# A selective scan with a routed mixture of experts: a tile's transposition moved by two steps, padding rows left unwritten, and the first decay moved ahead of a copy

## The chip, the core and the metric

The kernel runs on one core of one Trainium2 chip. The core has a matrix engine (TensorE, PE in the profile; its weight loads stand apart as PEld), a vector engine (VectorE, DVE), a scalar engine for activations (ScalarE, ACT), a general engine (GpSimd, POOL) and a sequencer that issues transfers (SyncE, SP). Each runs its own list of instructions in order; semaphores tie them together. Transfers between memory and the core run on 16 DMA engines that all queues share. The metric is the device time of one execution in microseconds (us), the median of several.

## What is computed

One sequence of 4096 tokens with 512 channels, in 32-bit floats. First a selective scan with a residual, then a mixture of 8 experts, two per token, with a residual:

```python
x = x + scan(layernorm(x))
x = x + moe(layernorm(x))
# scan: x_dbl = x @ x_proj_w.T; delta_r (128), B (16), C (16) are its parts
delta = softplus(delta_r @ dt_proj_w.T + dt_proj_b);  A = -exp(A_log)
h_t = exp(delta_t * A) * h_(t-1) + (delta_t * u_t) * B_t     # 512 channels x 16 states
y_t = sum_n h_t[:, n] * C_t[n] + u_t * D
# moe: x normalized by its root mean square, times router_scale / sqrt(512)
logits = x_norm @ router_logits;  the two largest of 8 choose the experts, weights = softmax over these two
out = sum over the two experts of weight * scale_e * ((gelu(x @ gate_e) * (x @ up_e)) @ down_e)
```

## The kernel before

**Scan.** The tokens come in 8 chunks of 512. A chunk has 64 scan steps, one for each of 16 states and 4 blocks of 128 channels, so there are 512 steps `st`. In step `st`, ACT makes the decay `exp(delta * a)` (`decay`, L846, into one of two PSUM banks), POOL the drive `delta * u * B` (`drive`, L633, into one of 8 buffers `dbu`), and DVE scans over the 512 tokens (`scan`, L1008). B of one state, copied to all partitions, is a row of `brep`: it is written to memory (`store_b`) and read back broadcast (`spread_b`), but for the very first state, which TensorE spreads itself. PE transposes each finished state five steps later (`transpose_h`, L1282, two banks), and DVE (`accumulate`, L1024, six steps later) adds it, weighted by C, into `x1`; in the first chunks part of this adding is done by ACT and PE instead. The next chunk's normalization and projections are spread over the same steps by fixed step numbers (`prologue`), and so is the routing of the chunk before (`epilogue`).

**Experts.** POOL scatters each chunk's routed rows, 2084 bytes each, into `sorted_rows` in memory, one region per expert (`send_rows`, L617, 128 rows at a time). 71 tiles of 128 such rows go through the experts. A tile takes 64 gate and up matmuls (`gate_up`, L1348) and 8 wide down matmuls (`down`, L1361) on PE. Its rows are loaded by SP (`load_rows`), transposed on PE and copied to `xT` by ACT (`transpose_rows`, L1333; `copy_xT`, L892) while the scan runs, and by DVE alone (`turn_rows`, L1043) once it is over. SP loads its weights: 2 MB for gate and up (`w_gu`, double-buffered; L521) and two halves of 512 KB for down (L538). POOL adds the weighted results into the output (`add_tile`, L662). A chunk's rows leave tiles partly filled: only after the last chunk are the tails padded. For that DVE writes, for each expert, the 128 slots behind its last row into `pad_slot` (in `table`, L1103), and POOL scatters 128 padding rows there (L718), eight times; tiles of the last batch are loaded after these writes.

**Order.** Every engine's list is written out by the step numbers. `piece_step` spreads the pieces of the tiles over the steps from `FIRST_SLOT` (164) on, by a table of how much PE has left over in a step; a last entry, `(-1, ROWS_T)`, puts the transposition of tile 0, which has no tile ahead of it. The copy to `xT` stands one step after the transposition. PSUM banks 4 to 7 are handed out by a rule in the order of use (`take_turn`). Since each engine works in order, an instruction that waits holds up all that stand behind it on its engine.

**Start.** Before the first step ACT makes the first chunk's four softplus blocks (`softplus_1`: three activations, `softplus_2`: one), copies B of the first state (`brep`), copies the rows of B that go to memory (`copy_b`, L814), and makes the decays of steps 0 and 1 in between; DVE turns each softplus into `delta` and `du` (`first_drive`, L1135 and L1137). On DVE the second `first_drive` stands ahead of the first scan.

```python
softplus_2(0, 0)
full(ac, "b", 0)
nc.scalar.copy(brep[:, 0], ring_bank("b", 0)[:]).then_inc(free("b", 0), 1)
copy_b(0)
softplus_1(0, 1)
softplus_2(0, 1)
ac.wait_ge(S["a_ready"], 1)
for k in range(2, KB):
    decay(k - 2)
    softplus_1(0, k)
    softplus_2(0, k)
```

## Time and profile before

| | |
|---|---|
| median of 3 runs | 1423.49 us (1423.46 to 1424.77) |
| the profiled execution, own time | 1425.42 us |
| its span, first to last instruction | 1423.7 us |
| PE busy | 1272.0 us (89%) |
| DVE busy | 1163.8 us (82%) |
| POOL busy | 997.0 us (70%) |
| ACT busy | 924.6 us (65%) |
| TensorE clock granted, mean | 0.968 |
| read from and written to memory | 284.36 MB, 47.00 MB |

The scan takes the first 1090 us or so, with DVE the busiest engine beside PE; in the rest only tiles are left, and PE is busy nearly all the time. The time outside the span is 1.7 us. In the rows below, an instruction's idle time is that of its engine just before it, and the arrow names what ended it.

### The profile page before, as it was taken

The numbers are of one execution on the slowest core, as the hardware profiler recorded it, in microseconds if no ns is written. First come the engines' busy times: TensorE is split into PE (matmuls) and PEld (weight loads), VectorE is DVE, ScalarE is ACT, GpSimd is POOL, SyncE is SP. The second block draws the span as 40 slices with busy tenths as digits, with TensorE's granted clock in tenths as the row PEclk, the third lists the DMA queues.
The fourth block names the chain that finished last, engine by engine and source line by source line (L and its number), as shares of the span: only waits on it lengthen the run. The fifth ranks groups of instructions, "written<-read, shape, count | busy, mean of one in ns | idle before, by whom it ended". The sixth has DMA issues, their size and how long they took to land. (4 is left out here: it accounts for less than half of the span.)

```text
span 1423.7 us, 26014 instructions
## 1 busy us (share of the span) xinstructions
PE 1272.0 (89%) x8278; PEld 974.3 (68%) x8278; DVE 1163.8 (82%) x1866; ACT 924.6 (65%) x1549; POOL 997.0 (70%) x890
## 2 busy tenths in 40 slices
PE   4588679667999999999999999999989979999996
PEld 2345345436778777867786778778767768878874
DVE  2998998899999999999999999999998635455450
ACT  4778678755896789578957895778554423333332
POOL 5998979877997899799969996999681511111111
PEclk9899899878999999999999999999999989999998
DMA  3111131236687888888878887878886999999995
GB/s 97 63 37 55 58 113 32 83 107 207 224 280 251 284 275 286 250 277 283 282 251 281 274 283 258 277 243 290 284 279 202 330 348 348 351 345 356 342 342 130
DMA packets 153480, 333.06 MB, mean 234 GB/s; under 512 B 32448, under 2 KB 32960, under 8 KB 153344
## 3 DMA queue, kind: packets, MB, share of 16 engines
q1 hardware_dynamic: 137280, 293.31, 59.3%
q0 software_dynamic: 16064, 38.09, 11.7%
q8 instruction: 66, 1.08, 0.3%
q14 instruction: 70, 0.57, 0.1%
HBM read 284.36 MB, written 47.00 MB: 233 GB/s over the span
## 5 line engine op out<-in xcount | busy, mean ns | idle before, releaser
L633 POOL TENSOR_TENSOR dbu<-du,brep 128x512 f32<-128x512 f32 x512 | 673.8, 1478 | 70.5 <-DVE h L1008 54.8
L1008 DVE TENSOR_TENSOR_SCAN h<-bank,state,dbu 128x512 f32<-128x512 f32 x512 | 647.4, 1274 | 41.9 <-ACT bank L846 40.0
L1348 PEld LDWEIGHTS bank<-xT,w_gu 128*128 128x128 f32 x4544 | 535.6, 193 | 46.5 <-issue 46.5
L1348 PE MATMUL bank<-xT,w_gu 128*128 128x128 f32 x4544 | 553.4, 276 | 7.6 <-issue 7.6
L846 ACT ACTIVATE bank<-delta,a_neg 128x512 f32<-128x512 f32 x512 | 350.8, 687 | 240.7 <-DVE h L1008 238.5
L1282 PEld LDWEIGHTS bank<-ident,h 128*128 128x128 f32 x2048 | 244.0, 146 | 238.0 <-DVE x L1024 96.7
L1282 PE MATMUL bank<-ident,h 128*128 128x128 f32 x2048 | 325.6, 285 | 89.6 <-DVE x L1024 66.0
L1024 DVE SCALAR_TENSOR_TENSOR x<-bank,ct,x 128x512 f32<-128x512 f32 x440 | 320.2, 728 | 11.4 <-PE bank L1282 10.7
L662 POOL DMA_INDIRECT out<-ysb,aux x71 | 112.4, 1583 | 249.5 <-ACT ysb L907 206.2
L1361 PE MATMUL bank<-w_down,act 128*128 128x512 f32 x432 | 208.1, 594 | 1.5 <-issue 0.8
L1130 DVE TENSOR_TENSOR act<-act,bank 128x512 f32<-128x512 f32 x71 | 48.4, 681 | 143.3 <-PE bank L1348 143.3
L907 ACT ACTIVATE ysb<-bank,aux 128x512 f32<-128x512 f32 x71 | 48.2, 679 | 151.7 <-PE bank L1361 135.8
L1043 DVE STREAM_TRANSPOSE xT<-xt 32x128 f32<-32x128 f32 x416 | 125.7, 302 | 9.2 <-DMA xt<-sorted_rows 3.8
L1361 PEld LDWEIGHTS bank<-w_down,act 128*128 128x128 f32 x432 | 71.6, 191 | 41.1 <-issue 40.2
L901 ACT ACT_TABLE_LOAD x71 | 91.1, 1283 | 1.3
L895 ACT ACT_TABLE_LOAD x71 | 91.1, 1283 | 1.3
L617 POOL DMA_INDIRECT sorted_rows<-rows,slot x64 | 64.5, 1008 | 34.8 <-DVE slot L1087 24.6
L1292 PE MATMUL bank<-xt,ident 128*128 128x512 f32 x144 | 81.4, 649 | 0.0
L899 ACT ACTIVATE act<-bank 128x512 f32<-128x512 f32 x71 | 42.4, 597 | 48.8 <-PE bank L1348 48.3
L1361 PE MATMUL bank<-delta,act 128*128 128x512 f32 x136 | 62.1, 593 | 0.0
L860 ACT ACTIVATE xt<-bank,ct 128x512 f32<-128x512 f32 x72 | 48.4, 673 | 4.0 <-PE bank L1282 3.8
L637 POOL TENSOR_TENSOR delta<-delta,zabs 128x512 f32<-128x512 f32 x28 | 39.8, 1423 | 3.0 <-ACT zabs L838 3.0
(156 smaller groups left out, 967.2 us busy)
## 6 DMA issues: line engine op xcount, KB each, us to landing
w_gu<-expert_weights SPq DMA_DIRECT2D x71, 2048.0 KB, 9.6
w_down<-expert_weights SPq DMA_DIRECT2D x108, 512.0 KB, 8.5
brep<-b_rows SPq DMA_DIRECT2D x127, 256.0 KB, 6.3
xt<-sorted_rows SPq DMA_DIRECT2D x71, 256.0 KB, 7.2
delta<-expert_weights SPq DMA_DIRECT2D x34, 512.0 KB, 10.9
x_in<-x SPq DMA_DIRECT2D x8, 1024.0 KB, 5.8
out<-x SPq DMA_DIRECT2D x8, 1024.0 KB, 12.8
aux<-sorted_rows SPq DMA_DIRECT2D x142, 0.5 KB, 6.1
```

What stands on the lines that cost most here:

```text
L633: gp.tensor_tensor(dbu[:, st % BR], du[:, c % 2, k], brep[:, m % BRR], ALU.mult).then_inc(S["dbu_ready"], 1)
L662: gp.indirect_dma_start(out=out, out_offset=bass.IndirectOffsetOnAxis(ap=aux[:, g % AUXR, 0:1].bitcast(I32), axis=0), in_=ysb[:, g % 2], i ...
L846: nc.scalar.activation(da[st % DAR][:], delta[:, c % 2, k], ACT.Exp, scale=a_neg[:, k, n:n + 1])\
L895: nc.scalar.preload_act_table_set("gelu_apprx_tanh_and_others")
L901: nc.scalar.preload_act_table_set("natural_log_exp_and_others")
L1008: V.tensor_tensor_scan(h[:, m % HG, k], da[st % DAR][:], dbu[:, st % BR], state[:, n, k:k + 1], ALU.mult, ALU.add).then_inc(S["scan_done"], 1)
L1024: V.scalar_tensor_tensor(x1[:, c % 2, t], hT[q % HTR][:], ct[:, c % 2, t, n:n + 1], x1[:, c % 2, t], ALU.mult, ALU.add).then_inc(S["acc_do ...
L1043: last = V.transpose(xT[j * SQ:(j + 1) * SQ, g % 2, :, i * SQ:(i + 1) * SQ], by_square[i * SQ:(i + 1) * SQ, j])
L1282: last = nc.tensor.transpose(hT[q % HTR][:, k * P:(k + 1) * P], h[:, m % HG, k, t * P:(t + 1) * P], ident[:])
L1292: last = nc.tensor.matmul(ring_bank("y", c, t)[:], ident[:], xt[:, t], start=n == 0, stop=n == states(c) - 1)
L1348: last = nc.tensor.matmul(ring_bank(what, g)[:, j * P:(j + 1) * P], w_gu[:, g % 2, k, half * H + j * P:half * H + (j + 1) * P], xT[:, g % ...
L1361: last = nc.tensor.matmul(ring_bank("o", g)[:], act[:, g % 2, k, :], down_w[b][:, k, :], start=k == 0, stop=k == KB - 1)
```

## The change

Three edits, independent of each other.

- `piece_step[(-1, ROWS_T)]` goes from step 161 to step 163: tile 0's transposition on PE stands two steps later, its copy on ACT too (step 164, from 162).
- `pad_slot` is worked out by a new function `pads` after the last table rather than ahead of it, in five instructions instead of one. Slots beyond the end of an expert's last tile get 67584 (`NOWHERE`) added, which is beyond the tensor; the eight scatters get a bound and leave such rows out. Of the 128 padding rows of an expert those stay that fill its last tile.
- At the start ACT makes the second softplus block's first half ahead of the `brep` copy, then the decay of step 0, the block's second half, and only then `copy_b`.

```diff
--- before.py
+++ after.py
@@ -33,6 +33,7 @@
     SCAN_STEPS = NC * UNITS
 
     REGION = T + P
+    NOWHERE = 2 * E * REGION
     TAG = DM
     WCOL = DM + 1
     ROW = DM + 1 + E
@@ -136,6 +137,8 @@
 
         cnt = sb("cnt", [P, E])
         pad_slot = sb("pad_slot", [P, E], I32)
+        tiles_i = sb("tiles_i", [P, E], I32)
+        beyond = sb("beyond", [P, E])
         t_i = sb("t_i", [1, E], I32)
         left = sb("left", [1, E])
         done = sb("done", [1, E])
@@ -297,7 +300,7 @@
 
 
         per_chunk = sum(room(s) for s in range(UNITS))
-        piece_step = {(-1, ROWS_T): FIRST_SLOT - 3}
+        piece_step = {(-1, ROWS_T): FIRST_SLOT - 1}
         st, held, begun = FIRST_SLOT, 0.0, 0
         for g in range(TILES + 1):
             for r in (range(PIECES) if g != TILES - 1 else LAST_ORDER):
@@ -717,7 +720,8 @@
                         for e in range(E):
                             gp.indirect_dma_start(out=sorted_rows,
                                                   out_offset=bass.IndirectOffsetOnAxis(ap=pad_slot[:, e:e + 1], axis=0),
-                                                  in_=pad_rows[:], in_offset=None).then_inc(S["pads_placed"], 16)
+                                                  in_=pad_rows[:], in_offset=None, bounds_check=E * REGION + P - 1,
+                                                  oob_is_err=False).then_inc(S["pads_placed"], 16)
                 c, s = prologue(st)
                 if c is not None:
                     if s == (GP_R_SOON if c in SOON else GP_R):
@@ -919,14 +923,16 @@
             softplus_1(0, 0)
             copy_cb(0)
             softplus_2(0, 0)
+            softplus_1(0, 1)
             full(ac, "b", 0)
             nc.scalar.copy(brep[:, 0], ring_bank("b", 0)[:]).then_inc(free("b", 0), 1)
+            ac.wait_ge(S["a_ready"], 1)
+            decay(0)
+            softplus_2(0, 1)
             copy_b(0)
-            softplus_1(0, 1)
-            softplus_2(0, 1)
-            ac.wait_ge(S["a_ready"], 1)
             for k in range(2, KB):
-                decay(k - 2)
+                if k > 2:
+                    decay(k - 2)
                 softplus_1(0, k)
                 softplus_2(0, k)
             copy_ct(0)
@@ -1033,6 +1039,14 @@
             def per_token(v):
                 return v.unsqueeze(2).broadcast_to([P, TB, E])
 
+            def pads():
+
+                own.link(V.tensor_scalar(tiles_i[:], cnt[:], float(P - 1), None, ALU.add))
+                own.link(V.tensor_scalar(tiles_i[:], tiles_i[:], P.bit_length() - 1, None, ALU.arith_shift_right))
+                own.link(V.scalar_tensor_tensor(beyond[:], tiles_i[:], float(P), cnt[:], ALU.mult, ALU.subtract))
+                own.link(V.tensor_scalar(beyond[:], beyond[:], pid[:], float(NOWHERE), ALU.is_le, ALU.mult))
+                V.scalar_tensor_tensor(pad_slot[:], region_next[:], pid[:], beyond[:], ALU.add, ALU.add).then_inc(S["pad_ready"], 1)
+
             def turn_rows(g):
 
                 dv.wait_ge(xt_in[g % XTR], (g // XTR + 1) * 16)
@@ -1098,9 +1112,6 @@
                 def per_tile(a):
                     return a.unsqueeze(1).broadcast_to([1, q, E])
 
-                if b == LAST:
-                    own.so_far()
-                    V.tensor_scalar(pad_slot[:], region_next[:], pid[:], None, ALU.add).then_inc(S["pad_ready"], 1)
                 own.link(V.tensor_scalar(t_i[:], cnt[0:1, :], float(P - 1) if b == LAST else 0.0, None, ALU.add))
                 own.link(V.tensor_scalar(t_i[:], t_i[:], P.bit_length() - 1, None, ALU.arith_shift_right))
                 own.link(V.tensor_tensor(left[:], t_i[:], done[:], ALU.subtract))
@@ -1188,6 +1199,8 @@
                         places(c)
                     if s == at["dv_table"] and c >= 1:
                         table(c)
+                        if c == LAST:
+                            pads()
                 if st in turn_at:
                     turn_rows(turn_at[st])
                 if st in range(X_STATS[2] + 1, X_STATS[2] + 1 + TB):
```

On ACT, at the start of the program, the rows from the first block's second half (`zabs<-zabs`, exp_z_ready) on, before; L829 to L834 are `softplus_1`, L838 `softplus_2`, L846 `decay`, L814 `copy_b`:

```order
L838 ACTIVATE zabs<-zabs 128x512 [waits exp_z_ready]
L923 COPY brep<-bank5 128x512 [waits ring_full1]
L814 COPY pad_rows<-bank6 16x512 [waits x1_stored,rows_out,ring_full2]
L829 ACTIVATE zabs<-bank4,bdt 128x512 [waits ring_full0]
L831 ACTIVATE delta<-bank4,bdt 128x512
L834 ACTIVATE zabs<-zabs 128x512 [waits z_ready]
L838 ACTIVATE zabs<-zabs 128x512 [waits exp_z_ready]
L846 ACTIVATE bank0<-delta,a_neg 128x512 [waits delta_ready,a_ready]
L829 ACTIVATE zabs<-bank7,bdt 128x512 [waits delta_ready,ring_full3]
```

The same stretch now:

```order
L842 ACTIVATE zabs<-zabs 128x512 [waits exp_z_ready]
L833 ACTIVATE zabs<-bank4,bdt 128x512 [waits ring_full0]
L835 ACTIVATE delta<-bank4,bdt 128x512
L838 ACTIVATE zabs<-zabs 128x512 [waits z_ready]
L928 COPY brep<-bank5 128x512 [waits ring_full1]
L850 ACTIVATE bank0<-delta,a_neg 128x512 [waits delta_ready,a_ready]
L842 ACTIVATE zabs<-zabs 128x512 [waits exp_z_ready]
L818 COPY pad_rows<-bank6 16x512 [waits x1_stored,rows_out,ring_full2]
L833 ACTIVATE zabs<-bank7,bdt 128x512 [waits delta_ready,ring_full3]
```

The decay of step 0 (bank0) moved from eighth to sixth place, `copy_b` (pad_rows) from third to eighth; between the block's Abs, Relu and Exp and its last half two other instructions now stand.

On PE, steps 161 to 164 of the program, before; `h` is `transpose_h`, `xn` belongs to the next chunk's prologue, `xt` is `transpose_rows`, `xT,w_gu` the first `gate_up`:

```order
L1221 MATMUL bank5<-ident,xn 128x128 [waits ring_free1]
L1221 MATMUL bank5<-ident,xn 128x128 x3
L1333 MATMUL bank6<-ident,xt 128x128 [waits ring_free2,xt_in0]
L1333 MATMUL bank6<-ident,xt 128x128 x3
L1282 MATMUL bank3<-ident,h 128x128 [waits acc_done]
L1282 MATMUL bank3<-ident,h 128x128 x3
L1282 MATMUL bank2<-ident,h 128x128 [waits acc_done]
L1282 MATMUL bank2<-ident,h 128x128 x3
L1221 MATMUL bank7<-ident,xn 128x128 [waits ring_free3]
L1221 MATMUL bank7<-ident,xn 128x128 x3
L1282 MATMUL bank3<-ident,h 128x128 [waits acc_done]
L1282 MATMUL bank3<-ident,h 128x128 x3
L1348 MATMUL bank4<-xT,w_gu 128x128 [waits ring_free2,w_gu_in0,ring_free0]
```

The same stretch now:

```order
L1234 MATMUL bank5<-ident,xn 128x128 [waits ring_free1]
L1234 MATMUL bank5<-ident,xn 128x128 x3
L1295 MATMUL bank3<-ident,h 128x128 [waits acc_done]
L1295 MATMUL bank3<-ident,h 128x128 x3
L1295 MATMUL bank2<-ident,h 128x128 [waits acc_done]
L1295 MATMUL bank2<-ident,h 128x128 x3
L1234 MATMUL bank6<-ident,xn 128x128 [waits ring_free2]
L1234 MATMUL bank6<-ident,xn 128x128 x3
L1346 MATMUL bank7<-ident,xt 128x128 [waits ring_free3,xt_in0]
L1346 MATMUL bank7<-ident,xt 128x128 x3
L1295 MATMUL bank3<-ident,h 128x128 [waits acc_done]
L1295 MATMUL bank3<-ident,h 128x128 x3
L1361 MATMUL bank4<-xT,w_gu 128x128 [waits ring_free3,w_gu_in0,ring_free0]
```

The transposition of `xt` moved behind two transpositions of the scan's state and one of `xn`; it and that of `xn` swapped banks 6 and 7. The first `gate_up` stands where it stood.

On DVE, the end of the last table and what follows it, now; before, one `TENSOR_SCALAR pad_slot<-region_next,pid` stood ahead of the table's first row:

```order
L1130 TENSOR_SCALAR e_f<-e_f 1x22
L1131 TENSOR_TENSOR t_row<-jt,e_f 1x22 [waits vec_own]
L1044 TENSOR_SCALAR tiles_i<-cnt 128x8
L1045 TENSOR_SCALAR tiles_i<-tiles_i 128x8 [waits vec_own]
L1046 SCALAR_TENSOR_TENSOR beyond<-tiles_i,cnt 128x8 [waits vec_own]
L1047 TENSOR_SCALAR beyond<-beyond,pid 128x8 [waits vec_own]
L1048 SCALAR_TENSOR_TENSOR pad_slot<-region_next,pid,beyond 128x8 [waits vec_own]
L1141 TENSOR_TENSOR act<-act,bank4 128x512 [waits ring_free3,ring_full0]
L1057 STREAM_TRANSPOSE xT<-xt 32x4x32 [waits ring_full0,xt_in0]
```

The product for a tile (`act<-act`) and the transposition of a tile's rows (`xT<-xt`) now stand behind five more instructions here.

## Rows read from the trace of the kernel before

**Rows 1.** The chain that ended last: start us, duration us, what.

```profile
1143.73 7.58 issue
1151.31 9.83 PE bank L1348 x64
...
1164.58 7.14 PE bank L1348 x64
```

**Rows 2.** Timeline of ACT, start: start, duration, engine, line, operation, [idle before <-releaser].

```profile
28.53 0.59 ACT L923 COPY brep<-bank 128x512 f32<-128x512 f32 x1 [0.69 <-PE bank L1257]
29.49 0.58 ACT L814 COPY pad_rows<-bank 16x512 f32<-16x512 f32 x1 [0.38 <-PE bank L1251]
29.97 0.68 ACT L829 ACTIVATE zabs<-bank,bdt 128x512 f32<-128x512 f32 x1
...
31.77 0.63 ACT L838 ACTIVATE zabs<-zabs 128x512 f32<-128x512 f32 x1
...
32.92 0.67 ACT L829 ACTIVATE zabs<-bank,bdt 128x512 f32<-128x512 f32 x1
```

**Rows 3.** Timeline of DVE, the first scan.

```profile
33.77 1.28 DVE L1008 TENSOR_TENSOR_SCAN h<-bank,state,dbu 128x512 f32<-128x512 f32 x1
```

**Rows 4.** DMA issues between 31.6 and 32.03 us: KB each, us to landing.

```profile
brep<-b_rows SPq DMA_DIRECT2D x1, 256.0 KB, 5.3
```

**Rows 5.** Timeline of POOL, from the fourth drive on.

```profile
39.82 27.10 POOL L633 TENSOR_TENSOR dbu<-du,brep 128x512 f32<-128x512 f32 x22 [1.67 <-DVE du L1137]
```

**Rows 6.** Timeline of PE, steps 161 to 170.

```profile
333.53 1.11 PE L1333 MATMUL bank<-ident,xt 128*128 128x128 f32 x4 [3.11 <-DMA xt<-sorted_rows]
...
337.56 1.95 PE L1348 MATMUL bank<-xT,w_gu 128*128 128x128 f32 x16
...
347.21 0.60 PE L1282 MATMUL bank<-ident,h 128*128 128x128 f32 x4
```

**Rows 7.** Timeline of DVE, steps 162 to 170.

```profile
330.09 1.27 DVE L1008 TENSOR_TENSOR_SCAN h<-bank,state,dbu 128x512 f32<-128x512 f32 x1
...
331.92 1.27 DVE L1008 TENSOR_TENSOR_SCAN h<-bank,state,dbu 128x512 f32<-128x512 f32 x1
335.53 0.75 DVE L1024 SCALAR_TENSOR_TENSOR x<-bank,ct,x 128x512 f32<-128x512 f32 x1 [2.34 <-PE bank L1282]
336.20 1.27 DVE L1008 TENSOR_TENSOR_SCAN h<-bank,state,dbu 128x512 f32<-128x512 f32 x1
...
348.39 0.72 DVE L1024 SCALAR_TENSOR_TENSOR x<-bank,ct,x 128x512 f32<-128x512 f32 x1
```

**Rows 8.** Timeline of PE, the next idle time.

```profile
357.56 0.66 PE L1282 MATMUL bank<-ident,h 128*128 128x128 f32 x4 [1.17 <-DVE x L1024]
```

**Rows 9.** Timeline of POOL, the tightest drive, and an addition that ACT waits for.

```profile
358.92 6.27 POOL L633 TENSOR_TENSOR dbu<-du,brep 128x512 f32<-128x512 f32 x5
...
371.43 1.26 POOL L637 TENSOR_TENSOR delta<-delta,zabs 128x512 f32<-128x512 f32 x1
```

**Rows 10.** Timeline of DVE, the scan of that drive.

```profile
362.93 1.27 DVE L1008 TENSOR_TENSOR_SCAN h<-bank,state,dbu 128x512 f32<-128x512 f32 x1
```

**Rows 11.** Timeline of ACT, the user of that addition.

```profile
374.45 0.67 ACT L829 ACTIVATE zabs<-bank,bdt 128x512 f32<-128x512 f32 x1
```

**Rows 12.** Windows, one stretch: us, busy us of PE, PEld, DVE, ACT, POOL, clock, DMA share, GB/s.

```profile
500.00:600.00 100.00, 97.13 (x698) 79.36 (x698) 94.28 (x130) 83.02 (x147) 89.78 (x80) 1.00 0.83 262
```

**Rows 13.** DMA issues between 1130.2 and 1131.2 us.

```profile
w_gu<-expert_weights SPq DMA_DIRECT2D x1, 2048.0 KB, 20.7
```

**Rows 14.** Queues, 1135 to 1139 us: packets, MB, share of 16 engines.

```profile
q0 software_dynamic: 293, 0.98, 62.1%
```

**Rows 15.** Timeline of DVE, the slots in the last table.

```profile
1116.51 0.23 DVE L1103 TENSOR_SCALAR pad_slot<-region_next,pid 128x8 int32<-128x8 f32 x1
```

**Rows 16.** Writes to sorted_rows: count, duration ns min/median/max, first and last start.

```profile
L718 POOL DMA_INDIRECT sorted_rows<-pad_rows,pad_slot x8: 963/963/973, 1128.8 to 1137.7; - x8
```

**Rows 17.** Timeline of ACT, the gelu behind the gap of PE.

```profile
1157.61 0.60 ACT L899 ACTIVATE act<-bank 128x512 f32<-128x512 f32 x1 [7.33 <-PE bank L1348]
```

## The prediction

> **What bounds the kernel now.** I read the chain that ended last first. In order of time its last quarter is an unbroken row of tiles on PE, 7.14 us of gate and up, then the down matmuls, with one hole: PE stands still for 7.58 us at 1143.73, and the 64 matmuls behind it take 9.83 us where the next tile's take 7.14 [rows 1]. So time by which the scan ends earlier moves that row of tiles, and time taken out of the hole shortens it. Then I went to the places of the three edits: at the start, the timeline of ACT shows what stands ahead of the first scan [rows 2, 3]; around step 161, the timelines of PE and DVE show a stall that they share [rows 6, 7]; in the hole, the list of transfers shows what PE waits for. The weights asked for between 1130.2 and 1131.2 took 20.7 us, so they landed as PE went on at 1151.31 [rows 1, 13].
>
> **The start.** ACT loses time at two copies that wait for PE: 0.69 us ahead of `brep` and 0.38 us ahead of `copy_b`. An activation that needn't wait starts 0.1 us before its predecessor has ended (29.97 against 29.49 + 0.58), so each loss is 0.1 us more: 1.07 + 0.2 = 1.3 us [rows 2]. The new order puts three activations that wait for nothing ahead of both copies, which covers both waits. The first scan stands on DVE behind the second `first_drive`, which needs the logarithm at 31.77; that comes 1.3 us earlier, and so does the third block (32.92). The first scan goes from 33.77 to about 32.5 [rows 2, 3]. The decay of step 0, also moved, isn't what it waits for.
>
> What is late next is B of the second state. `copy_b` ended at 30.07 and will end just ahead of the third block, at 32.92 - 1.3 = 31.6, so 1.55 us later. SP's queue moves with it: the store of B, the next x behind it, and the broadcast of the second state, issued at about 31.7 and landed 5.3 us later, at 37.0 [rows 4]; now 38.6. POOL needs it for the fifth drive, which was at 39.82 + 27.10/22 = 41.05 [rows 5] and is now due at 39.75. That leaves 1.15 us. From here POOL is seamless for 27 us, and DVE follows it. Value: 1.3 us gained; bounds 0 (the broadcast late, or the gain waited off before step 161) and 1.4.
>
> **Tile 0's transposition.** In step 161 PE stops for 3.11 us until the tile's rows land, with the scan's transpositions queued behind; ACT stops at the copy to `xT`, with the next decay behind it; DVE stops 2.34 us for a transposed state [rows 6, 7]. Two scans 1.83 us apart (330.09, 331.92) are followed by one 4.28 us later (336.20): 2.45 us lost. Two steps later, PE reaches this place at about 334, after two transpositions of the state and one of `xn`, with the rows landed at 333.5. The wait of PE is gone, and ACT's copy, two steps later as well, finds its transposition nearly done.
>
> Not all 2.45 us remain. The first `gate_up` needs that copy, which now stands behind the decay of step 166, which waits for scan 164: 331.92 + 1.83 + 1.27 = 335.0, then some 0.7 for the decay and 0.6 for the copy, so 336.3 where it was 337.56 [rows 6, 7]. PE gains 1.25 us, and then works without a pause until 1.17 us ahead of 357.56 [rows 8]. In that stretch DVE can gain on PE only by the time that a transposed state lies ready; the least is 348.39 - 347.81 = 0.58 us [rows 6, 7]. So 1.25 + 0.58 = 1.8 us. POOL stays where it was, since it waits there for a store that SP issues. Its tightest drive, the first of five from 358.92, ends at 360.2 for a scan at 362.93, 2.7 us to spare [rows 9, 10]; its addition at 371.43 ends at 372.69, and ACT uses it at 374.45, 1.75 us to spare [rows 9, 11]. That is the tightest, so I take 1.75 us. Bounds: 0, if PE, 97% busy afterwards [rows 12], makes DVE wait later; 2.45, if it has the room. The other moves cost nothing: the transpositions of `xt` and `xn` swap two banks and wait for neither before, and SP's load of tile 2, which waits for `xt`'s, comes after two register loads that cover it; uncovered it would cost the 2 us of two steps.
>
> **The padding.** Routing the reference's inputs gives the experts 1038, 1037, 1081, 1078, 905, 1071, 963 and 1019 rows; 640 rows are missing to whole tiles, so 384 of 1024 padding rows are no longer written. The software queue moved 0.98 MB in 62.1% of 4 us, 2.5 us of all 16 engines per MB [rows 14]. 1024 rows of 2084 bytes are 2.13 MB, or 5.4 us; 384 rows are 2.0 us. SP's transfers queue for 20 us beside it [rows 13], so the DMA engines are full; what is left out lets the weights land earlier, and the hole ends when they land.
>
> But a load is whole when its last part has landed, and the rows left out are the last of each 128. Of the lower 64 rows of the eight writes 62 of 512 go, of the upper 322. If the DMA engines that carry the lower rows have only 12% less to do, the weights land 0.12 x 5.4 = 0.65 us earlier. No row says which engine carries which row; the term lies between 0 (a row left out is moved all the same) and 2.0 us. I take 0.65 us, since both readings of the queue's row give at least that.
>
> The Trainium skill, "DMA: Bandwidth & Descriptors", section "The descriptor swizzle", describes a 128-partition transfer as fixed groups of partitions per DMA engine, the lower 64 on engines 0 to 7. By it engine 0, with partitions 0 to 3 and 32 to 35, would keep 60 of 64 rows; by our estimate the term would be 0.35 us and the forecast 0.3 us later. No run here shows it.
>
> The five DVE instructions cost some 0.2 us each, as the one now there does (0.23), 0.9 us more in all [rows 15]. They delay a product and a transposition that PE needs a tile later, over 7 us [rows 1], and a row load of SP that queues behind 20 us of transfers [rows 13]; the slots are ready at about 1121.5, and POOL's first padding write starts at 1128.8 [rows 16]. Cost: nothing; uncovered, 0.9 us.
>
> **Sum.** 1.3 + 1.75 + 0.65 = 3.7 us. The profiled execution took 1425.42 us, 1.7 of it outside its span; less 3.7 that is 1421.7. The median of the runs shown lies 1.93 us below that execution, so **1419.8 us**.
>
> **Rivals.**
> - *The second gain is waited off.* For: PE is nearly always busy afterwards, so DVE may only meet it sooner [rows 12]. Against: PE does wait for DVE at 357 [rows 8]. Then 1.3 + 0.65 = 1.95 us, 1421.5.
> - *The padding is spread evenly over the DMA engines.* Then 1.3 + 1.75 + 2.0 = 5.05 us, 1418.4, and the 2.7 us that the matmuls behind the hole lose (9.83 against 7.14) may shrink by up to 1.4. For: the term is read straight off the queue. Against: the rows left out lie at one end.
> - *The rows left out are moved all the same*, so the third edit does nothing: 3.05 us, 1420.4. The trace has no write with a bound to tell.
> - *Slower: bounded writes are slow to issue.* The eight take POOL about 1.0 us each [rows 16] and stand ahead of its next addition into the output, for which ACT waits; behind that ACT has 7.33 us of idle time before its next gelu [rows 17]. An eighth of that, 0.9 us more per write, is free; from there each 0.1 us costs 0.8. At 2.6 us more per write it is 13.5, less the gains of 3.7: 1433. Nothing in the profile speaks for so much.
>
> **Chances.** The forecast 0.46 (its own range 1418.9 to 1421.0), the second gain waited off 0.22, even spreading 0.18, rows moved all the same 0.08, slower 0.06. The range of 1417.0 to 1422.4 holds the first four with most of their bounds. A measurement of this kernel can't tell less than 0.2%, 2.85 us, from no change. Faster by more: 0.41 of the forecast, the even spreading and half of the fourth, 0.63. Within: 0.31, mainly the second. Slower: 0.06.
>
> **What would show it.** Right: the first scan at 32.5, and no wait of POOL for `brep` near 40; no wait of PE for the transfer at tile 0's transposition, and scans 1.83 us apart through step 164; the last scan some 3 us earlier; a hole of PE near 7 us. Wrong: new waits of DVE or ACT between 340 and 400 (the second gain lost), a hole of 5.5 us or less (spread evenly), padding writes of POOL over 1.9 us each.

## The result and the profile after

The changed kernel took **1421.16 us**, the median of 10 runs (1419.41 to 1423.71), where the kernel before took 1424.14 us on the same chip: a ratio of 0.998 (95% interval 0.9972 to 0.9988), some 3 us faster. A second set of runs gave 1420.44 against 1423.09 us, the same ratio of 0.998 (0.9971 to 0.9989). The prediction was 1419.8 us with a range of 1417.0 to 1422.4, so the time lies in the range. The sum behind it doesn't hold: two of its three terms came to almost nothing in the time, and the third was two to four times as large. The rest of this document shows that.

The runs spread over 4.3 us where those of before spread over 1.4 us; in the second set it was 3.1 against 2.6 us. The profiled execution took 1423.65 us, one of the longest of its ten, so one profile isn't enough for an account; below, several profiles of the change and of its parts are set side by side.

**The start** went as the prediction had it. The timelines of ACT and DVE of the changed kernel; L833 is the first activation of a softplus, L928 the copy to `brep`, L818 `copy_b`:

```profile
24.56 0.69 ACT L833 ACTIVATE zabs<-bank,bdt 128x512 f32<-128x512 f32 x1 [1.47 <-PE bank L1284]
...
28.89 0.61 ACT L928 COPY brep<-bank 128x512 f32<-128x512 f32 x1
29.36 0.74 ACT L850 ACTIVATE bank<-delta,a_neg 128x512 f32<-128x512 f32 x1
29.98 0.66 ACT L842 ACTIVATE zabs<-zabs 128x512 f32<-128x512 f32 x1
30.50 0.56 ACT L818 COPY pad_rows<-bank 16x512 f32<-16x512 f32 x1
...
32.04 1.28 DVE L1014 TENSOR_TENSOR_SCAN h<-bank,state,dbu 128x512 f32<-128x512 f32 x1
```

Neither copy waits any more [rows 2], and the first scan is at 32.04 instead of 33.77 [rows 3]. Not all of these 1.73 us are the edit's. The first softplus, which nothing in the change touches, began at 24.56 here and in the kernel before at

```profile
25.06 0.69 ACT L829 ACTIVATE zabs<-bank,bdt 128x512 f32<-128x512 f32 x1 [1.47 <-PE bank L1271]
```

That point lies anywhere from 23.5 to 25.2 us in the profiles of this study. So every lead below (how much earlier a scan starts than before) is counted from it: 1.23 us at the first scan, 1.45 at the next.

**Steps 22 to 32.** There the lead goes. The windows of 62 to 69 us (columns: window, its length, busy time of PE, PEld, DVE, ACT, POOL, granted clock, DMA share, GB/s), first before and then after, each with PE's pair of 512-column matmuls that follows a transposed state, and two rows of ACT and of DVE after:

```profile
62.00:69.00 7.00, 3.88 (x22) 2.26 (x21) 6.63 (x7) 6.73 (x16) 6.67 (x10) 1.00 0.21 71
...
66.70 1.02 PE L1292 MATMUL bank<-xt,ident 128*128 128x512 f32 x2
```

```profile
62.00:69.00 7.00, 5.25 (x16) 3.32 (x17) 6.82 (x8) 5.62 (x11) 6.67 (x9) 0.59 0.11 37
...
65.31 1.92 PE L1305 MATMUL bank<-xt,ident 128*128 128x512 f32 x2
...
70.50 0.69 ACT L864 ACTIVATE xt<-bank,ct 128x512 f32<-128x512 f32 x1 [1.69 <-PE bank L1295]
...
83.99 0.69 ACT L864 ACTIVATE xt<-bank,ct 128x512 f32<-128x512 f32 x1 [1.29 <-PE bank L1295]
...
71.80 1.28 DVE L1014 TENSOR_TENSOR_SCAN h<-bank,state,dbu 128x512 f32<-128x512 f32 x1 [0.57 <-ACT bank L850]
...
85.30 1.29 DVE L1014 TENSOR_TENSOR_SCAN h<-bank,state,dbu 128x512 f32<-128x512 f32 x1 [0.31 <-ACT bank L850]
```

The granted clock is 0.5, the 1.2 GHz level, from 63.3 to 70.1 and again from 77.0 to 83.8 us. The pair of matmuls takes 1.92 us instead of 1.02, and PE is busy for 5.25 us of the window with 16 matmuls where it was for 3.88 with 22 (not quite the same ones). ACT waits for its transposed states, the decays come late, and DVE waits for them. Before, the only half-clock stretch between 60 and 90 us was 77.8 to 81.2. The lead falls from 1.31 us at step 21 to 0.18 at step 25, in the first stretch, and to -0.24 at step 33, in the second.

**Tile 0.** The stall is gone as forecast. Timelines of PE and DVE after, at the rows that answer to [rows 6, 7], and below them the windows of 336 to 340 us, before and after:

```profile
333.55 1.06 PE L1346 MATMUL bank<-ident,xt 128*128 128x128 f32 x4
334.40 1.06 PE L1295 MATMUL bank<-ident,h 128*128 128x128 f32 x4
336.14 3.75 PE L1361 MATMUL bank<-xT,w_gu 128*128 128x128 f32 x16 [0.68 <-ACT xT L896]
339.68 0.66 PE L1295 MATMUL bank<-ident,h 128*128 128x128 f32 x4
...
331.65 1.28 DVE L1014 TENSOR_TENSOR_SCAN h<-bank,state,dbu 128x512 f32<-128x512 f32 x1
...
333.48 1.28 DVE L1014 TENSOR_TENSOR_SCAN h<-bank,state,dbu 128x512 f32<-128x512 f32 x1
...
340.38 0.75 DVE L1030 SCALAR_TENSOR_TENSOR x<-bank,ct,x 128x512 f32<-128x512 f32 x1 [1.96 <-PE bank L1295]
...
342.57 0.75 DVE L1030 SCALAR_TENSOR_TENSOR x<-bank,ct,x 128x512 f32<-128x512 f32 x1 [0.25 <-PE bank L1295]
```

```profile
336.00:340.00 4.00, 4.00 (x31) 3.98 (x30) 4.00 (x6) 2.32 (x5) 0.00 (x0) 0.84 0.97 328
```

```profile
336.00:340.00 4.00, 3.86 (x19) 3.89 (x20) 2.42 (x3) 1.86 (x3) 0.00 (x0) 0.53 0.95 315
```

PE no longer waits for the rows, and the scans of steps 163 and 164 are 1.83 us apart where they were 4.28. Step 164 gains 2.45 us. The first `gate_up` starts at 336.14, 0.2 us from the 336.3 forecast, but its 16 matmuls take 3.75 us instead of 1.95 [rows 6]: the clock is 0.5 from 329.6 to 339.8, where before it was back at 1.0 at 337.2. Behind them the next transposition starts at 339.68, and before it was at 339.35. DVE waits 1.96 and 0.25 us for it, and at step 168 the whole gain is gone. At the last scan the lead is -0.17 us.

**The hole.** The chain of waits after, the transfer of the tile's weights, the padding writes, and the software queue over the whole span:

```profile
1143.39 6.06 issue
1149.45 10.30 PE bank L1361 x64
...
w_gu<-expert_weights SPq DMA_DIRECT2D x1, 2048.0 KB, 18.4
...
L721 POOL DMA_INDIRECT sorted_rows<-pad_rows,pad_slot x8: 972/972/997, 1128.5 to 1137.5; - x8
...
q0 software_dynamic: 16064, 37.30, 11.5%
```

The hole is 6.06 us instead of 7.58 [rows 1], the weights take 18.4 us instead of 20.7 [rows 13], and a bounded write keeps POOL for 972 ns where one of all rows took 963 [rows 16]. The queue had 38.09 MB in as many packets before; 0.79 MB less is 384 rows of 2084 bytes. So rows left out aren't moved, though their packets stay. The 64 matmuls behind the hole take 10.30 us, at a clock of 0.5 until 1155.6.

### The profile page after: what moved, and what is told of

Same layout as the page of the kernel before. It is cut to its first block and busy times, and to the rows that moved or that the text cites. A ratio compares the mean times of both kernels' runs of the same rounds, so it can differ in the third digit from the quotient of the medians.

```text
span 1421.9 us, 26026 instructions
## 1 busy us (share of the span) xinstructions
PE 1276.7 (90%) x8278; PEld 977.8 (69%) x8278; DVE 1165.0 (82%) x1870; ACT 924.1 (65%) x1549; POOL 996.1 (70%) x890
## 3 DMA queue, kind: packets, MB, share of 16 engines
q0 software_dynamic: 16064, 37.30, 11.5%
## 5 line engine op out<-in xcount | busy, mean ns | idle before, releaser
L1305 PE MATMUL bank<-xt,ident 128*128 128x512 f32 x144 | 85.7, 681 | 0.0
L654 POOL TENSOR_TENSOR x<-xn,d_row 128x512 f32<-128x512 f32 x24 | 35.1, 1462 | 10.1 <-DMA out<-x 8.2
```

The lines of the kernel that those rows point to most:

```text
L1305: last = nc.tensor.matmul(ring_bank("y", c, t)[:], ident[:], xt[:, t], start=n == 0, stop=n == states(c) - 1)
```

## The experiments

The theory after the first comparison: both scan gains are real, and TensorE's half clock takes them back, wherever it happens to fall; what is left is the padding's. The main rival: something fixed in the order of the work takes them (ACT, POOL, the broadcast of B, or PE having no room).

Leads in us against before, worked out as (start of the scan - start of ACT's first softplus), before less the run; positive is earlier. For instance at step 164 of the changed kernel: (336.20 - 25.06) - (333.48 - 24.56) = 2.22.

| run | step 1 | step 33 | step 163 | step 164 | step 168 | step 511 | half clock in 60 to 90 us |
|---|---|---|---|---|---|---|---|
| changed, first profile | 1.45 | -0.24 | -0.23 | 2.22 | -0.20 | -0.17 | 63.3-70.1, 77.0-83.8 |
| start alone | 1.46 | -0.17 | -0.11 | -0.05 | -0.05 | 0.14 | 63.2-70.1, 76.9-83.7 |
| tile 0 alone | 0.01 | 0.03 | 0.10 | 2.55 | -0.17 | -0.08 | 77.4-80.8 |
| padding alone | 0.00 | -0.04 | -0.02 | -0.01 | -0.25 | -0.25 | 64.6-68.0 |
| changed, second profile | 1.46 | 0.46 | 0.50 | 2.96 | 0.37 | 0.51 | 62.4-69.2 |
| filled at the start | 1.46 | 1.37 | 0.36 | 2.81 | 0.32 | 0.41 | none |
| filled at tile 0 | 1.46 | -0.17 | -0.74 | 1.71 | 0.16 | 0.26 | 63.6-70.4, 77.3-84.1 |
| filled in the hole | 1.46 | 0.59 | 0.67 | 3.12 | 0.58 | 0.73 | 61.9-68.7 |
| padding spread | 1.46 | -0.06 | 0.02 | 2.47 | -0.24 | -0.12 | 64.2-71.0, 77.8-81.2 |
| filled at all three | 1.45 | 1.41 | 1.42 | 3.87 | 3.19 | 3.14 | none |
| the same, padding spread | 1.46 | 1.49 | 1.52 | 3.97 | 3.29 | 3.31 | none |
| start and tile 0 | 1.46 | 0.60 | 0.63 | 3.08 | 0.57 | 0.60 | 62.4-69.2 |
| before, filled at all three | 0.01 | 0.04 | 0.08 | -0.60 | -0.59 | -0.43 | none |

**The start alone.** The kernel before with the new order of the start:

```diff
+            softplus_1(0, 1)
             full(ac, "b", 0)
             nc.scalar.copy(brep[:, 0], ...)
-            copy_b(0)
-            softplus_1(0, 1)
-            softplus_2(0, 1)
             ac.wait_ge(S["a_ready"], 1)
+            decay(0)
+            softplus_2(0, 1)
+            copy_b(0)
```

> The start alone: the new order of ScalarE at the beginning, without the other two edits. Theory A (what a scan gains early is given back where TensorE's granted clock happens to fall to 0.5, at 63 to 84 us): the first scans are 1.3 to 1.5 us earlier, and between 65 and 90 us at least 0.5 us of it is lost, with waits of ScalarE for TensorE's transpositions there; the median is 0.3 to 0.8 us under before. Theory B (no loss by the clock; the gain stands until the last scan): the lead at step 100 is still 1.3 us and the median is 1.3 us under before. Theory C (the late broadcast of B costs it): GpSimd waits for brep near 38 us; nothing is gained at all.

Measured: 1423.07 against 1423.09 us, ratio 0.9996 (0.9987 to 1.0005). 1.46 us of lead at step 1, and -0.17 left at step 33, with the two waits of ACT for PE in the same places as in the changed kernel. Theory A in the trace; the loss was even more than it said, and the median isn't the 0.3 to 0.8 us under before that it gave. Theory C is out: POOL's row from 37.9 us on has no wait for `brep`.

**Tile 0 alone.** One number:

```diff
-        piece_step = {(-1, ROWS_T): FIRST_SLOT - 3}
+        piece_step = {(-1, ROWS_T): FIRST_SLOT - 1}
```

> Tile 0's transposition alone, one step ahead of its slot. Theory A (the first gate_up runs at whatever clock TensorE has just then): scan 164 is 2.4 us earlier in any case; if the granted clock at 336 to 340 us is 0.5 the 16 matmuls take 3.7 us and scan 168 is at most 0.4 us earlier than before; if it is 1.0 they take 1.95 us and scan 168 is 1.5 to 2 us earlier. The median is between 0 and 1.8 us under before, and its runs spread over more than 1 us. Theory B (what the prediction said: 1.25 + 0.5 us kept at either clock): median 1.75 us under before.

Measured: 1423.96 us, ratio 1.0 (0.999 to 1.0009). Step 164 is 2.55 us earlier and step 168 0.17 later; the first 16 matmuls of `gate_up` took 3.75 us in a stretch at 0.5 that lasted from 326.5 to 340.2. Theory A for a half-clock pass, but for the median: it said up to 1.8 us under before, and 0.9 us over it was measured, within the interval no change. The runs spread over 6.1 us. Theory B, the prediction's, is out.

**The padding alone.** The bound and the five instructions of `pads`, without the other edits.

> The padding alone: bounded writes, five VectorE instructions. Theory A (the rows left out lie on DMA engines that matter about as much as the rest): PE's hole at 1144 us goes from 7.58 to about 6.0 us and the median is 1.5 to 2.0 us under before. Theory B (the lower partitions' engines set the end, as the prediction took it): the hole is 6.9 us, median 0.65 us under before. Theory C (by the grouping of partitions): 0.35 us. Up to the hole nothing changes: every scan within 0.1 us of before.

Measured: 1421.80 us, ratio 0.999 (0.9981 to 0.9999): 1.3 us faster, anything from 0.1 to 2.7. The hole is 5.57 us and the weights took 18.3 us. The hole is 0.4 us shorter than theory A's, the time lies between A and B. The scans stay within 0.04 us up to step 164, and are 0.25 us late behind it, where the first 16 matmuls took 2.60 us.

**The change once more**, for a second profile.

> All three edits again, a second profile of the changed kernel. Theory A (both scan gains hang on where TensorE's granted clock falls, which differs between executions): step 164 again 2.4 us earlier than its own step 163 would give, but the lead at the last scan may differ from the 0.3 us of the first profile, by 0 to 3.5 us, in proportion to how many half-clock stretches fall on 63 to 84 and 336 to 340 us. Theory B (the loss has a fixed place in the order of the work): the last scan is again 0.3 us ahead of before, within 0.2 us. Median 3.0 us under before.

Measured: 1420.44 us. The last scan is 0.51 us ahead, where the first profile had -0.17, and the first profile had one half-clock stretch more ahead of step 33. Theory A for the start; B's fixed loss is out. (The 0.3 us of the expectations is counted from the start of the span; counted so, the last scan is 1.5 us ahead here.) The first `gate_up` met the half clock again (3.75 us) and DVE waited 2.12 and 0.25 us. It did so in all seven profiles with the moved transposition and no filling there (3.75 or 3.76 us).

**Filling TensorE at the start.** The next three runs give PE something to do that changes no value, to hold its clock. Here, ahead of each step's work:

```diff
+                if st in range(10, 40):
+                    for _ in range(2):
+                        nc.tensor.matmul(ring_bank("y", 0, 0)[:, 0:P], ident[:], zero_p[:], start=False, stop=False)
                 if PE_LAG <= st < SCAN_STEPS + PE_LAG:
                     transpose_h(st - PE_LAG)
```

> The changed kernel with filler on TensorE between steps 10 and 39: two matmuls by zero a step, added to a sum that is open there, so the sum doesn't change. Theory A (the start's gain is lost to the half granted clock at 62 to 84 us): the granted clock stays 1.0 from 55 to 90 us, ScalarE's waits of 1.7 and 1.3 us for a transposed state near 70 and 84 us go, and the lead that the first scans have, 1.8 us over the same kernel's first drive, still stands at step 100. The median falls by up to 1 us against the changed kernel. Theory B (ScalarE or GpSimd itself has no room for the gain): the clock stays up and the lead is lost all the same, at 70 to 86 us, to waits for something other than TensorE.

Measured: 1421.54 against 1423.55 us, ratio 0.9987 (0.9977 to 0.9996), so no gain over the changed kernel. The expectations here count the lead from POOL's first drive, which waits for the copy to `brep` that the edit itself makes 0.57 us later; their 1.8 is 1.23 in the table. The clock stays 1.0, ACT's two waits near 70 and 84 us are gone, and the lead stands at 1.37 us at step 33, so the loss of 70 to 86 us was the clock's. But step 44 loses 0.9 us, and the lead doesn't stand until step 100 as theory A had it. The windows of 62 to 69 and 90 to 100 us, and ACT at that step:

```profile
62.00:69.00 7.00, 5.56 (x37) 4.42 (x38) 6.86 (x8) 5.82 (x12) 6.67 (x9) 1.00 0.12 37
90.00:100.00 10.00, 10.00 (x54) 6.83 (x53) 10.00 (x12) 7.13 (x14) 8.53 (x8) 1.00 0.11 26
...
101.10 0.69 ACT L866 ACTIVATE xt<-bank,ct 128x512 f32<-128x512 f32 x1 [1.34 <-PE bank L1297]
```

PE has no idle time at all from 90 to 100 us, filler included (before, it was busy for 9.49 of these 10 us), and ACT waits for it at 101.10. Whether the filler or a lack of room does that, this run can't tell; the run with all three fillings does.

**Filling TensorE ahead of tile 0**, each transposition of a state twice in steps 154 to 166:

```diff
-                for k in range(KB):
+                for k in range(KB) if q + PE_LAG not in range(154, 167) else list(range(KB)) * 2:
                     last = nc.tensor.transpose(hT[q % HTR][:, k * P:(k + 1) * P], ...)
```

> The changed kernel with every transposition of the scan's state done twice from step 154 to 166, into the same place, so that TensorE is busy ahead of tile 0. Theory A (the gain of the moved transposition is lost because the first gate_up runs at half the granted clock): the clock is 1.0 at 335 to 340 us, the first 16 matmuls take 1.95 us where they took 3.75, VectorE's wait behind them is under 0.5 us, and scan 168 keeps 1.5 to 2.2 us of the 2.4 us that scan 164 gains. Median 1 to 2 us under the changed kernel. Theory B (the work of the next steps fills the room at either clock): the 16 matmuls take 1.95 us and scan 168 has kept less than 0.5 us.

Measured: 1421.41 us, ratio 0.9983 (0.9973 to 0.9992), the changed kernel's within the interval. PE and DVE there:

```profile
337.01 2.02 PE L1361 MATMUL bank<-xT,w_gu 128*128 128x128 f32 x16 [1.43 <-ACT xT L896]
338.87 1.04 PE L1295 MATMUL bank<-ident,h 128*128 128x128 f32 x8
...
339.94 0.75 DVE L1030 SCALAR_TENSOR_TENSOR x<-bank,ct,x 128x512 f32<-128x512 f32 x1 [0.65 <-PE bank L1295]
...
342.57 0.75 DVE L1030 SCALAR_TENSOR_TENSOR x<-bank,ct,x 128x512 f32<-128x512 f32 x1 [0.69 <-PE bank L1295]
```

The 16 matmuls take 2.02 us and step 168 keeps 0.90 us over step 163 (0.16 + 0.74), where it kept 0.03 in the first profile and lost 0.13 in the second. Neither theory's number: A's cause, half of its size, and not its 1 to 2 us in the median. The doubled transpositions behind the `gate_up` (1.04 us instead of 0.60) stand in front of the ones DVE waits for, and the filling already cost 0.6 us at steps 157 and 158.

**Filling the hole.** 36 transpositions ahead of tile 47's wait for its weights:

```diff
                 if j == 0 and half == 0:
+                    for i in range(36 if g == 47 else 0):
+                        nc.tensor.transpose(ring_bank(what, g)[:, 0:P], ident[:], ident[:])
                     pe.wait_ge(w_gu_in[g % 2], (g // 2 + 1) * 16)
```

> The changed kernel with 36 transpositions of the identity, 4 us of work, put into TensorE's hole at 1143 us, into the bank that the waiting tile overwrites. Theory A (the pause costs a second time, through the granted clock after it): the 64 matmuls behind the hole take 7.3 us where they took 9.0 to 10.3, the hole itself is 4 us shorter and the filled time plus the rest of the hole is what it was, and the median is 1.7 to 3 us under the changed kernel. Theory B (what stands behind the hole waits for its own weights anyway): the 64 matmuls are faster, and a new wait of 1.7 to 3 us comes at the next down or gate_up; no change of the median.

Measured: 1419.46 against 1423.55 us, ratio 0.9976 (0.9967 to 0.9986). PE there, and in the second profile of the change, which has no filler:

```profile
1141.68 4.09 PE L1356 MATMUL bank<-ident 128*128 128x128 f32 x36
1146.90 7.41 PE L1363 MATMUL bank<-xT,w_gu 128*128 128x128 f32 x64 [1.12 <-DMA w_gu<-expert_weights]
```

```profile
1147.48 9.01 PE L1361 MATMUL bank<-xT,w_gu 128*128 128x128 f32 x64 [4.66 <-issue]
```

The 64 matmuls take 7.41 us, as theory A said, and no later wait of PE takes the 1.6 us back in this trace (the next idle time is 0.32 us). The median is about 1 us under the changed kernel's, with overlapping intervals, so less than A's 1.7.

**The padding spread.** Partition p takes row 37p mod 128 of the 128 behind an expert's last, so the rows left out no longer lie at one end:

```diff
+                own.link(V.tensor_scalar(spread_i[:], pid[:], 37.0, None, ALU.mult))
+                own.link(V.tensor_scalar(spread_i[:], spread_i[:], P - 1, None, ALU.bitwise_and))
+                own.link(V.tensor_copy(spread[:], spread_i[:]))
 ...
-                own.link(V.tensor_scalar(beyond[:], beyond[:], pid[:], float(NOWHERE), ALU.is_le, ALU.mult))
-                V.scalar_tensor_tensor(pad_slot[:], region_next[:], pid[:], beyond[:], ALU.add, ALU.add).then_inc(S["pad_ready"], 1)
+                own.link(V.tensor_scalar(beyond[:], beyond[:], spread[:], float(NOWHERE), ALU.is_le, ALU.mult))
+                V.scalar_tensor_tensor(pad_slot[:], region_next[:], spread[:], beyond[:], ALU.add, ALU.add).then_inc(S["pad_ready"], 1)
```

> The changed kernel with the unused padding rows spread over all 128 partitions (row 37p mod 128 for partition p) instead of lying at the upper end. Theory A (what the padding costs is shared evenly by the DMA engines): nothing changes, the gate and up weights of the hole's tile take 18.1 us from issue to landing, as in the three runs with the edit so far (17.6 to 18.4; 19.5 to 20.7 in the three without it), and the median is within 0.7 us of the changed kernel. Theory B (each engine carries fixed partitions, and the engines of the lower ones set the end, as the prediction took it): the transfer takes another 1.3 to 1.6 us less, the hole is shorter by as much, and the median is 1.3 us lower.

Measured: 1420.70 us, ratio 0.9978 (0.9969 to 0.9988), the changed kernel's. The transfer took 16.3 us. Time as in A, transfer as in B; the pair below repeats it.

**All three fillings**, the first two cut to where their own runs had room (the filler at the start also has 112 columns now instead of 128), the 36 transpositions in the hole as they were.

```diff
-                if st in range(10, 40):
+                if st in range(10, 30):
 ...
-                for k in range(KB) if q + PE_LAG not in range(154, 167) else list(range(KB)) * 2:
+                for k in range(KB) if q + PE_LAG not in range(159, 165) else list(range(KB)) * 2:
```

> The changed kernel with the three fillings of TensorE, each cut to where its own run showed room: two matmuls by zero a step only in steps 10 to 29 (not where TensorE is busy anyway, from 85 us), the state's transpositions doubled only in steps 159 to 164 (not behind the first gate_up), and the 36 transpositions in the hole. Leads are counted against before from GpSimd's first drive on. Theory A (the clock took both gains): the clock stays 1.0 from 55 to 100 and from 325 to 345 us, the lead at step 163 is 1.8 us or more (1.0 with the earlier filling, 0.3 to 1.2 without one), and step 168 has 1.4 to 2.0 us more lead than step 163 (-0.1 to -0.3 without filling). The 64 matmuls behind the hole take 7.4 us. Median 1416 to 1418 us. Theory B (TensorE has no room for more than about 1 us at 85 to 105 us, and none behind the first gate_up, at either clock): the clock stays up, the lead at step 163 is about 1.0 us again and step 168 gains under 0.6 us over it. Median about 1419 us, as with the hole's filling alone.

Measured: **1415.71 against 1423.24 us**, ratio 0.9954 (0.994 to 0.9968), the fastest kernel of the study. Windows of three stretches, PE and DVE at tile 0, and PE at the hole:

```profile
62.00:69.00 7.00, 5.88 (x40) 4.74 (x41) 6.86 (x8) 5.82 (x12) 6.67 (x9) 1.00 0.11 37
332.50:340.00 7.50, 7.45 (x56) 6.24 (x55) 7.04 (x9) 3.88 (x7) 1.33 (x2) 1.00 0.84 251
1144.40:1152.00 7.60, 7.60 (x65) 7.40 (x66) 0.19 (x1) 3.39 (x4) 1.57 (x1) 1.00 1.05 373
...
334.41 2.02 PE L1365 MATMUL bank<-xT,w_gu 128*128 128x128 f32 x16
...
336.91 0.75 DVE L1032 SCALAR_TENSOR_TENSOR x<-bank,ct,x 128x512 f32<-128x512 f32 x1 [0.21 <-PE bank L1297]
...
339.10 0.75 DVE L1032 SCALAR_TENSOR_TENSOR x<-bank,ct,x 128x512 f32<-128x512 f32 x1 [0.25 <-PE bank L1297]
...
1140.06 4.09 PE L1358 MATMUL bank<-ident 128*128 128x128 f32 x36
1144.36 7.41 PE L1365 MATMUL bank<-xT,w_gu 128*128 128x128 f32 x64 [0.20 <-DMA w_gu<-expert_weights]
```

Theory A in every stretch that matters, with a median 0.3 us under its range: 1.42 us of lead at step 163 (1.99 counted as the expectation counts), 1.77 more at step 168, 3.14 at the last scan. The clock did fall to 0.5 from 325.6 to 332.4 us, against the expectation, but was back ahead of the first `gate_up`. With 1.41 us held from step 33 to step 163, the loss at step 44 in the earlier run was its filler's own; PE has the room.

**The same with the padding spread.**

> The kernel of the run before with the unused padding rows spread over the 128 partitions (row 37p mod 128), a second comparison for this edit with less noise from the clock. Theory A (shared evenly): the same median within 0.6 us and the same time from issue to landing of the hole's gate and up weights within 0.6 us. Theory B (fixed partitions for each engine): 1.3 to 1.6 us less of both.

Measured: 1416.53 us, ratio 0.9952 (0.9939 to 0.9966). The transfer took 15.3 us where it took 16.7 without spreading, 1.4 us less, and again nothing of it is in the time. The load was issued 0.8 us later, so the tile behind the hole starts 0.64 us earlier than without spreading (1143.72 against 1144.36). PE keeps this until the tile at 1175.57 (1176.20 without), and loses it at 1187.36 (1186.84 without), where it waits 1.05 us for weights whose own transfer took 14.0 us, and 13.0 without. Theory B by the transfer. By the time rather A, though the median is 0.8 us higher, more than A's 0.6, and the intervals of the two runs don't exclude a gain of 1.3 us. Why the later transfer is longer stays open.

**The start and tile 0 together, all padding written.**

> The start and tile 0 together, all padding rows written as before. Theory A (the padding carries most of the whole change's gain): the median is within 0.8 us of before, 1.5 to 2.5 us above the changed kernel; the hole's weights take 19.5 to 20.7 us; the lead at step 163 is 0.3 to 1.2 us and the tile's transposition adds nothing by step 168. Theory B (the two scan edits together are worth more than the sum of their own runs, which were 0.0 and 0.9 us slower): median 1.4 us or more under before.

Measured: 1423.18 against 1423.24 us, ratio 0.9997 (0.9988 to 1.0006). Theory A, with a lead of 0.63 us at step 163, 0.57 at step 168, and 19.5 us for the hole's weights: the two scan edits are worth nothing that can be measured, and the padding carries the whole change's gain.

**The kernel before, filled** at the same three places, with 52 transpositions in its longer hole.

> The kernel before, none of the three edits, with the same three fillings (52 transpositions in the hole, which is longer there). Theory A (the three edits are worth what the prediction summed, once the clock doesn't take it back): the hole's filling shortens the 64 matmuls from 9.8 to 7.4 us and the early fillings do next to nothing, since before has only one short half-clock stretch at 77.8 us that it doesn't wait for; median 1420 to 1422 us, so that the same three edits, 1415.7 us with fillings, are worth 4.5 to 6 us. Theory B (the fillings alone made the 7.5 us, and the edits are worth no more under them than the 2.7 us without): median 1417.5 to 1418.5 us.

Measured: 1422.97 against 1424.57 us, ratio 0.9991 (0.9982 to 1.0), a gain of 1.3 to 1.6 us, with the 64 matmuls behind the hole at 7.41 us. These runs were on another chip, where the kernel before was 1.3 us slower than in the last, so the gain is what to compare: theory A's 1420 to 1422 us would be one of 1.2 to 3.2, B's 1417.5 to 1418.5 some 5. It is A's. The 0.6 us that the scan loses here at step 164 are the filling's: behind the tile's transposition PE makes 16 transpositions of the state in 3.34 us where it made 8 in 1.91, and DVE waits 3.02 us where it waited 2.34. With the fillings on both sides, the three edits are worth 0.9954 against 0.9991, about 5.3 us (some 5.9 by the medians), where they are worth 2.7 to 3.0 us without. By the two intervals the 5.3 can be anything from about 3 to 7.5, and 0.4 us of it is what the filling costs the kernel before up to its last scan; that the edits are worth more once the clock is held rests on the leads more than on the times.

## Why the prediction came out as it did

- **The start, 1.3 us: the lead was right, and the term fell to its lower bound.** ACT lost no time at the copies, the third block's softplus came 1.46 us earlier, and the late broadcast of B held nobody up. The step that failed is "From here POOL is seamless for 27 us, and DVE follows it", taken as the end of the matter. After these 27 us DVE waits for ACT's decays, not for POOL, and ACT waits for PE. By the table, two half-clock stretches between 60 and 90 us leave -0.23 to 0.02 us at step 163 (apart from the run whose filling costs 0.6 us just ahead of it), one leaves 0.50 to 0.67, none 1.42 to 1.52 where PE isn't overfilled.
- **Tile 0, 1.75 us: right in the mechanism, and nothing of it arrived.** The stall went, the first `gate_up` started within 0.2 us of the forecast. The step that failed is "PE gains 1.25 us, and then works without a pause": it took the row of 1.95 us [rows 6] for the duration at the earlier place. Before, PE's clock was back at 1.0 at 337.2, just ahead of the `gate_up` at 337.56; 1.4 us earlier the same matmuls ran at 0.5 and took 1.8 us longer. In both runs with all fillings the term is 1.77 us, so its size was right for a clock that nothing in the prediction secured.
- **The padding, 0.65 us: mis-sized.** It measured 1.3 to 2.4 us, about 2. From the last scan to the end, the five profiles of the change and its padding part without hole filling or spreading are 1.44 to 3.58 us shorter than before (mean 2.8), the four with all padding written and no filling 0 to 1.32 (mean 0.8). The transfer of the tile's weights took 17.2 to 18.4 us in these five and 19.5 to 20.7 in those four. With the hole filled on both sides, the stretch is 3.1 us shorter than in the filled kernel before, and 1.6 with the padding spread. In time, 1.3 us (0.1 to 2.7) alone, and 2.4 us as the difference between the whole change and the two scan edits (0.998 against 0.9997). The step that failed is the choice between the bounds: "If the DMA engines that carry the lower rows have only 12% less to do". The rival *spread evenly*, with its 2.0 us read off the queue, had the size. That the engines share the rows evenly isn't shown by it: then spreading the rows would not have shortened the transfer once more.
- The Trainium skill, "DMA: Bandwidth & Descriptors", section "The descriptor swizzle", led to an estimate of 0.35 us by its groups of partitions; it describes a transfer to the partitions, and these rows leave them. Neither the time nor the transfer agrees with the estimate: 1.3 to 2.4 us were gained, and the hole's weights took 2.0 us less (means of the five and the four). The shorter transfers under spreading, by 1.4 us in the filled pair, do point its way. Which engine carries which row stays open.
- *Rows left out are moved all the same* is out by the queue's bytes, *slower* by POOL's 972 ns a write. *The second gain is waited off* came true in its outcome, by a new wait of DVE at 340 us, three steps after the stall, and not in the full stretch behind it that the prediction had in mind. The sign "the last scan some 3 us earlier" failed: it started at 1087.25 us after (1086.07 in the second profile) and at 1087.58 before.
- **The sum.** Predicted 1.3 + 1.75 + 0.65; measured by the parts' own runs 0.0, 0.9 slower and 1.3 faster, and the whole 2.7 to 3.0 faster. Each of these is uncertain by about 1 us, and so is a sum over them; the two scan edits together (0.1 us faster) and the padding alone (1.3) come to 1.4, which the intervals don't separate from the whole. The forecast came within 1.4 us by luck: a term that was too small stood against two of which nothing arrived.

The trace of before held a warning: its granted clock is 0.76 in the window of 76 to 83 us, 0.68 in that of 322 to 336, 0.84 in that of 336 to 340 and 0.50 in that of 1148 to 1156. The prediction read durations from rows and didn't ask at which clock each row ran, and whether the moved work would run at the same.

## What to carry to other kernels

A matmul's duration belongs to the clock of the moment, so ask of each row that a prediction moves at which granted clock it ran and what TensorE does just ahead of its new place. Removing a wait of TensorE can cost a later one its clock, or only move work into a slow stretch: before more waits are tuned away, fill TensorE's thin stretches with harmless work, in steps where it has idle time and not where it is full. Edits that are worth nothing in the time may then show their worth: the two scan edits kept 3.14 us of lead up to the last scan with the fillings, and nothing that the time showed without. One profile isn't enough to see this where the clock falls at other places in the next execution.

## What the runs showed that was not expected

- The granted clock fell at different places in executions of one kernel: between 60 and 90 us the two profiles of the change have it at 0.5 from 63.3 to 70.1 and 77.0 to 83.8, and from 62.4 to 69.2 only. The Trainium skill, "TensorE: Matmul & The Clock Gate", section "What's actually happening", says of a kernel's first matmuls that the number of slow ones differs from run to run with the gate's phase. The traces show the same in the middle of a kernel: the first 16 matmuls of `gate_up` took 1.95 us in the kernel before and 2.60 with the padding alone, though the two do the same work until then.
- The first softplus of ACT began between 23.5 and 25.2 us, 1.7 us apart in kernels that do nearly the same until then: more than the 1.3 us that the padding alone gained in its run.
- A bounded padding write took POOL about as long as one of all rows (972 against 963 ns) and sent as many packets (16064 in the queue), with 0.79 MB less in them.
